# Cross-attention and a routed MLP: rows gathered per token tile, pages in two portions, four row buffers, and the residual added on DVE

### What is the reference?

```python
x = x + xattn(layernorm(x), ctx)
h = layernorm(x)
scores = sigmoid(h @ gate_w.T)
idx = top_k(masked(scores + gate_bias), 8)      # best 4 of 8 groups of 8 experts
w = 2.5 * take(scores, idx) / sum(take(scores, idx))
routed = sum over idx of w * (silu(h @ Wg[e].T) * (h @ Wu[e].T)) @ Wd[e].T
shared = (silu(h @ Sg.T) * (h @ Su.T)) @ Sd.T
out = x + routed + shared
```

### Which lines change?

The token tiles are routed in two portions, of 12 groups and of 4. Each has pages of its own, 448 and 192, so there are 640 pages and 160 steps, and a table of its own. SP loads rows as soon as the first portion's table and row writes are there and attention is done with its memory; after 24 steps it loads the second table and waits for all row writes. A row holds only the 128 values. The results of a step are stored by SP in page order, and POOL gathers the eight results of each token with eight indirect DMAs per token tile, by the row numbers that routing gave, which are kept for all groups; the gathers of a group wait until the steps that hold its pages are stored. DVE combines one tile at a time from four buffers, after a fixed step. There are four buffers of rows to write instead of two. The shared experts start with step 24. The residual is added by DVE when the projection is there, and PE no longer adds x by a product with the identity. The expert steps of ACT and DVE are written out instead of looped.

```diff
 EPS = 1e-5
 GUESS = float(0x5F3759DF)
 TOKENS = NT * P
-PAGES = TOKENS * K // P + E
+PORTIONS = (12, 4)
+PORTION_PAGES = tuple(n * G * K + E for n in PORTIONS)
+PAGES = sum(PORTION_PAGES)
 TC = -(-PAGES // P)
...
-AHEAD = CLEARS - NG
+ROWS_RING = 4
+STEPS = BG
+ITERS = STEPS // 8
+SHARED_FROM = 3
...
-        routed_rows = nc.dram_tensor("routed_rows", [XROWS, RW], F32, kind="Internal").ap()
+        routed_rows = nc.dram_tensor("routed_rows", [XROWS, D], F32, kind="Internal").ap()
         normed_t = nc.dram_tensor("normed_t", [NG * P, G * P], F32, kind="Internal").ap()
         page_words = nc.dram_tensor("page_words", [TC, P], I32, kind="Internal").ap()
-        expert_out = nc.dram_tensor("expert_out", [TOKENS * K, D], F32, kind="Internal").ap()
+        expert_out = nc.dram_tensor("expert_out", [XROWS, D], F32, kind="Internal").ap()
...
+        BACK_STEP = [24 + (12 * (n + 1) + 4) // 5 + 2 for n in range(NT)]
...
-            def load_table():
-                sp.wait_ge(d_tab, 1)
+            def load_table(n, first, last):
+                sp.wait_ge(d_tab, n + 1)
+                wait(sp, s_tab, 16 * n)
                 sp.dma_start(page_words.rearrange("c p -> p c"), t_exp_i[:, :], allow_slow_non_contiguous=True
                              ).then_inc(s_tabw, 16)
-                sp.wait_ge(s_tabw, 16)
-                sp.dma_start(tile_exp[0:1, :],
-                             page_words.rearrange("c p -> (c p)").rearrange("(a n) -> a n", a=1)[:, 0:PAGES]
+                sp.wait_ge(s_tabw, 16 * n + 16)
+                sp.dma_start(tile_exp[0:1, first:last],
+                             page_words.rearrange("c p -> (c p)").rearrange("(a n) -> a n", a=1)[:, first:last]
                              ).then_inc(s_tab, 16)
...
+            def store_rows(j, q):
+                sp.wait_ge(d_by, j + 1)
+                sp.dma_start(expert_out[bass.ds(j * (G * P), G * P), :].rearrange("(u p) d -> p u d", p=P),
+                             ring_y[q % RING]).then_inc(s_yst[q % RING], 16)
...
-            load_table()
+                    if not isinstance(i, int) or 8 * i + q >= 5:
+                        store_rows(8 * i + q - 5, q + 3)
+            load_table(0, 0, PORTION_PAGES[0])
+            sp.wait_ge(d_res, NT)
+            for r in range(ROWS_RING):
+                sp.wait_ge(s_scat[r], 16 * G * K * PORTIONS[0] // ROWS_RING)
+            expert_loads(0, shared=False)
+            with sp.Fori(1, SHARED_FROM) as i:
+                expert_loads(i, shared=False)
+            load_table(1, PORTION_PAGES[0], PAGES)
             sp.wait_ge(s_norm, 16 * NG)
-            sp.wait_ge(a_res, NT)
-            for p in range(2):
-                sp.wait_ge(s_scat[p], 16 * G * K * NG // 2)
-            expert_loads(0, combine=False)
-            with sp.Fori(1, 3) as i:
-                expert_loads(i, combine=False)
-            expert_loads(3)
-            with sp.Fori(4, NG) as i:
+            for r in range(ROWS_RING):
+                sp.wait_ge(s_scat[r], 16 * G * K * NG // ROWS_RING)
+            expert_loads(SHARED_FROM)
...
+            expert_loads(ITERS - 1, shared=False)
+            for j in range(STEPS - 5, STEPS):
+                store_rows(j, j)
...
-            def scatter(i2, p):
-                pool.wait_ge(s_clear[(p + AHEAD) % 2], 16 * (i2 + ((p + AHEAD) // 2 + 1)))
-                pool.wait_ge(d_slots, 2 * i2 + (p + 1))
+            def scatter(g, clears):
+                for n in range(clears - 2, clears):
+                    pool.wait_ge(s_clear[n % 2], 16 * (n // 2 + 1))
+                pool.wait_ge(d_slots, g + 1)
                 pool.sem_inc(g_turn, 1)
...
-            def send(j, r):
-                pool.wait_ge(d_by, j + 1)
-                pool.sem_inc(g_turn, 1)
-                for u in range(G):
-                    nc.gpsimd.indirect_dma_start(
-                        out=expert_out, out_offset=bass.IndirectOffsetOnAxis(ap=idx_ring[r][:, u:u + 1], axis=0),
-                        in_=ring_y[r][:, u, :], in_offset=None, bounds_check=TOKENS * K - 1,
-                        oob_is_err=False).then_inc(s_ysc[r], 16)
-            with pool.Fori(0, BG // 4) as i:
-                for q in range(4):
-                    send(4 * i + q, q)
+                            out=routed_rows, out_offset=bass.IndirectOffsetOnAxis(ap=slots[:, g, u, k:k + 1], axis=0),
+                            in_=rows[r][:, u, :], in_offset=None).then_inc(s_scat[r], 16)
+            def gather(g, steps):
+                for r in range(RING):
+                    pool.wait_ge(s_yst[r], 16 * steps // RING)
+                for u in range(G):
+                    wait(pool, d_fin, G * g + u - (G - 1))
+                    for k in range(K):
+                        nc.gpsimd.indirect_dma_start(
+                            out=back_ring[u][:, k * D:(k + 1) * D], out_offset=None, in_=expert_out[0:steps * G * P, :],
+                            in_offset=bass.IndirectOffsetOnAxis(ap=slots[:, g, u, k:k + 1], axis=0)
+                        ).then_inc(s_back[u], 16)
+            for g in range(NG):
+                scatter(g, g + 3 if g < PORTIONS[0] else g + 5)
+            for g in range(NG):
+                gather(g, 8 * (g + 3 if g < PORTIONS[0] else g + 5))
...
-            def residual_out(t):
-                act.wait_ge(p_proj, t + 1)
-                nc.scalar.activation(xres[:, t * D:(t + 1) * D], PROJ, ACT.Copy).then_inc(a_res, 1)
-            def rows_normed(g, p):
+            def rows_normed(g):
+                r = g % ROWS_RING
                 act.wait_ge(d_xn2, g + 1)
-                for u in range(G):
-                    last = nc.scalar.activation(rows[p][:, u, 0:D], xres[:, bass.ds((G * g + u) * D, D)],
+                wait(act, s_scat[r], 16 * G * K * (g // ROWS_RING))
+                for u in range(G):
+                    last = nc.scalar.activation(rows[r][:, u, :], xres[:, bass.ds((G * g + u) * D, D)],
...
+            def residual(t):
+                dve.wait_ge(p_proj, t + 1)
+                xt = xres[:, bass.ds(t * D, D)]
+                v.tensor_tensor(xt, PROJ, xt, ALU.add).then_inc(d_res, 1)
...
-                    v.max(rows[p][:, u, D:D + K], tmp2[:, u, :])
+                    v.max(places[:, u, :], tmp2[:, u, :])
                 v.tensor_tensor(room[:, :], fresh[:, :], over[:, :], ALU.subtract)
                 drain()
-                v.tensor_scalar(slots[p][:, :, :], rows[p][:, :, D:D + K], -1.0, None, ALU.add).then_inc(d_slots, 1)
+                v.tensor_scalar(slots[:, g, :, :], places[:, :, :], -1.0, None, ALU.add).then_inc(d_slots, 1)
...
-            def table():
+            def next_portion(first):
+                v.memset(room[:, :], 0.0)
+                v.tensor_copy(next_row[:, :], limit[:, :])
+                v.memset(n_rows[:, :], float(first * P))
+                drain()
+            def table(n):
+                wait(dve, s_tabw, 16 * n)
...
+                if three:
+                    residual(s - 3)
+                    drain()
+                    tile_stats(s - 3, (u - 3) % G)
+                    drain()
                 if two:
                     attn_norm(s - 2)
-                if three:
-                    dve.wait_ge(a_res, s - 2)
-                    tile_stats(s - 3, (u - 3) % G)
...
+                    if g - 1 == PORTIONS[0]:
+                        table(0)
+                        next_portion(PORTION_PAGES[0])
...
-            def places(j, lap, q):
-                r = q % RING
-                dve.wait_ge(s_rin[r], 16 * (lap + 1))
-                wait(dve, s_ysc[r], 16 * G * lap)
-                own = own_key[:, bass.ds(j * G, G)].rearrange("p (u a) -> p u a", a=1).to_broadcast([P, G, K])
-                v.tensor_tensor(key_later[:, :, :], rin[r][:, :, D:D + K], own, ALU.is_gt)
-                drain()
-                v.tensor_reduce(key_rk[:, :], key_later[:, :, :], X, ALU.add)
-                drain()
-                v.tensor_tensor(idx_ring[r][:, :], key_rk[:, :], rin[r][:, :, D + K], ALU.add)
-            def scaled(j, r):
+            def scaled(j):
+                r = j % RING
                 dve.wait_ge(p_by, j + 1)
+                wait(dve, s_yst[r], 16 * (j // RING))
                 sc = b_sig[r].rearrange("p b u w -> p (b u) w")[:, :, I:WG1].to_broadcast([P, G, D])
                 v.tensor_tensor(ring_y[r], PY.rearrange("p (u d) -> p u d", d=D), sc, ALU.mult).then_inc(d_by, 1)
...
-            def combine(g, k):
-                dve.wait_ge(s_back[k], 16 * g + 16)
-                parts = back_ring[k]
+            def combine(n):
+                dve.wait_ge(s_back[n % G], 16 * K * (n // G + 1))
+                part = back_ring[n % G]
                 for half in (4, 2, 1):
                     w = half * D
-                    v.tensor_tensor(parts[:, :, 0:w], parts[:, :, 0:w], parts[:, :, w:2 * w], ALU.add)
```

(111 more changed lines are left out.)

140 lines of the change are left out of this document (50 added, 90 removed).

### What does the profiler show before the change?

One profiled execution on the slowest core, in us unless ns is written; L12 is line 12 of the kernel. 1 busy time (PEld: TensorE's weight loads), 2 busy tenths in 40 slices (PEclk: granted clock), 3 DMA queues, 4 the chain that ended last, 5 costly groups with the idle time before them and its releaser, 6 DMA issues.

```text
span 1542.9 us, 36092 instructions
## 1 busy us (share of the span) xinstructions
PE 1188.6 (77%) x11872; PEld 929.2 (60%) x11873; DVE 953.4 (62%) x3039; ACT 629.8 (41%) x1326; POOL 1074.5 (70%) x1112
## 2 busy tenths in 40 slices
PE   6988898888888888720198888788888878888770
PEld 3656666666666666510177666666766666676660
DVE  5468778867777777652055446666666566665553
ACT  4656656656556565310033333333333233333330
POOL 1026777777777777777567777777777777777774
PEclk9999999999999899855599999999999999999895
DMA  9953333333333452123234455555455555555432
GB/s 307 240 139 116 126 125 125 126 125 126 124 126 125 136 170 63 64 63 55 76 106 115 114 163 176 168 170 164 150 150 151 171 170 169 173 172 158 150 118 68
DMA packets 155502, 213.46 MB, mean 138 GB/s; under 512 B 23711, under 2 KB 109096, under 8 KB 150943
## 3 DMA queue, kind: packets, MB, share of 16 engines
q1 hardware_dynamic: 109160, 133.71, 28.8%
q0 software_dynamic: 34816, 69.57, 14.2%
q10 hardware_dynamic: 11414, 8.67, 1.8%
HBM read 93.57 MB, written 122.46 MB: 140 GB/s over the span
## 4 chain that ended last, share of the span: by engine, by line
PE 29%; POOL 20%; DVE 17%; issue 16%; DMA 8%; ACT 6%; DVEq 4%; POOLq 1%; SPq 0%; ACTq 0%
POOL routed_rows L475 15%; PE banks L1328 8%; DMA expert_out<-arena,idx_ring 6%; POOL expert_out L490 6%; DVEq L716 3%; PE banks L1157 3%; PE banks L1177 3%; PE banks L1193 2%; DVE arena L1045 2%; DVE arena L1047 2%; PE banks L1348 2%; DVE arena L1073 2%; PE banks L1338 2%; PE banks L1137 2%; PE banks L1363 2%
## 5 line engine op out<-in xcount | busy, mean ns | idle before, releaser
L490 POOL DMA_INDIRECT expert_out<-arena,idx_ring x576 | 575.1, 998 | 193.4 <-issue 162.5
L475 POOL DMA_INDIRECT routed_rows<-rows,slots x512 | 493.8, 965 | 252.4 <-issue 152.0
L1328 PE MATMUL banks<-wall,arena 128*128 x1152 | 234.2, 351 | 28.3 <-issue 14.2
L1328 PEld LDWEIGHTS banks<-wall,arena 128*128 128x128 f32 x1152 | 192.4, 207 | 63.5 <-issue 63.1
L566 ACT ACTIVATE arena<-banks 77x512 f32<-77x512 f32 x256 | 137.9, 588 | 190.9 <-PE banks L1177 186.3
L663 ACT ACTIVATE arena<-banks 128x512 f32<-128x512 f32 x144 | 86.0, 597 | 285.1 <-PE banks L1319 285.1
L1045 DVE TENSOR_TENSOR arena<-arena,banks 128x352 f32<-128x352 f32 x144 | 74.9, 520 | 178.6 <-ACT arena L669 178.0
L1348 PE MATMUL banks<-ident,arena 128*88 128x128 f32 x576 | 94.9, 289 | 101.7 <-DVE arena L1047 101.7
L1338 PE MATMUL banks<-wall,arena 88*128 x1152 | 163.6, 288 | 0.8 <-ACT arena L676 0.8
L1338 PEld LDWEIGHTS banks<-wall,arena 88*128 88x128 f32 x1152 | 159.0, 206 | 1.4 <-issue 1.2
L778 DVE TENSOR_REDUCE row_min<-banks 128x8 f32<-128x616 f32 x128 | 101.7, 794 | 86.3 <-PE banks L1157 84.1
(11 more groups left out here) (171 smaller groups left out, 1776.5 us busy)
## 6 DMA issues: line engine op xcount, KB each, us to landing
routed_rows<-zeros SPq DMA_DIRECT2D x18, 2192.0 KB, 11.0
arena<-routed_rows SPq DMA_DIRECT2D x144, 274.0 KB
arena<-expert_out SPq DMA_DIRECT2D x16, 1024.0 KB
route_space<-expert_out SPq DMA_DIRECT2D x16, 1024.0 KB
expert_out<-arena,idx_ring POOLq DMA_INDIRECT x576
routed_rows<-rows,slots POOLq DMA_INDIRECT x512
normed_t<-xn_t ACTq DMA_DIRECT2D x16, 256.0 KB
arena<-normed_t SPq DMA_DIRECT2D x16, 256.0 KB
```

The lines of the kernel that those rows point to most:

```text
L475: nc.gpsimd.indirect_dma_start(out=routed_rows, out_offset=bass.IndirectOffsetOnAxis(ap=slots[p][:, u, k:k + 1], axis=0), in_=rows[p][:, u ...
L490: nc.gpsimd.indirect_dma_start(out=expert_out, out_offset=bass.IndirectOffsetOnAxis(ap=idx_ring[r][:, u:u + 1], axis=0), in_=ring_y[r][:, ...
L1328: last = mm(banks[:, u // 2, (u % 2) * WGU:(u % 2 + 1) * WGU], b_xt[:, u * P:(u + 1) * P], wflat[:, bass.ds(ex[u], WST)][:, 0:WGU], start= ...
```

### What were the times without the change?

| what | value |
|---|---|
| time, median of 3 runs | 1541.22 us (1540.0 to 1544.1) |
| the profiled execution's own time | 1544.59 us |
| its span | 1542.9 us |
| PE busy | 1188.6 us (77%) |
| POOL busy | 1074.5 us (70%) |
| DVE busy | 953.4 us (62%) |
| ACT busy | 629.8 us (41%) |
| HBM read, written | 93.57 MB, 122.46 MB |

### Did it help?

Faster: a run takes 3.2% less time than it did.

The changed kernel takes 1491.93 us (median of 4 runs, 1489.09 to 1496.17) where the kernel before takes 1541.51 us (median of 4 runs): a ratio of 0.968 (95% interval 0.965 to 0.971). It is faster by 50 us, about half of the 93.5 us that were forecast.

A forecast was written before the change was run, and what follows sets the result against it. The prediction took GpSimd's queue to bound the kernel: first gather at 772 us, 512 gathers at 1.30 us ending at 1438 us, plus 10 us for the last combine and store, gave 1448 us, range 1422 to 1490 us.

The forecast's parts named there:

- GpSimd sets the time before: Kernel before: GpSimd's 512 row writes end at 759 us, its sends run from 777 to 1527.6 us, 1.30 us each.
- this gap: GpSimd, between the last row writes and the first send: the 18 us without work should be lost.
- attention and routing: Start of the kernel: through at 706 us before, to end near 650 us without DVE's row-write wait and PE's identity product.
- the residual on DVE off the path: DVE during attention: adding the residual there costs no time, since attention has slack against the row writes.
- the product with the identity on TensorE: TensorE during attention: removing it, together with DVE's wait for row writes, lets attention and routing end near 650 us.
- The waits for the two row buffers: DVE during attention: waits for row writes, about once a group, go with four buffers, helping attention end near 650 us.
- The first gather: GpSimd: starts at 772 us, after 24 steps that end at 756 us, loading the second table and storing pages.
- the 24 steps: Expert steps before the first gather: about 4.4 us each, run while GpSimd still writes, ending at 756 us.
- 512 gathers at 1.30 us: GpSimd's queue after 772 us: replaces 576 sends, 83 us less, and ends at 1438 us.
- the 16 added steps: Expert steps, 160 for 144: not on the path while a step stays below 4.6 us.
- The last combine and store: End of the kernel, after the last gather at 1438 us: adds 10 us, giving 1448 us.

### Why the change gained 3.2% and not 6%

The main cause of the gain is that the expert steps start while GpSimd still writes the last rows. With the first load made to wait for all writes again, and all else of the change kept, the kernel took 1569.8 us, 78 us more than the changed kernel's 1491.9 us and 28 us more than the kernel before. The first result of a step moved from 775.7 to 705.6 us, 70.1 us sooner. Since the results no longer leave through GpSimd (before, DVE waited 135 us in all for sends to be through), steps run at TensorE's pace: 4.51 us on average instead of 5.13 us, so that 160 of them take 16.4 us less than 144 did. They end at 1422.7 us where the 144 ended at 1509.1 us, 86.5 us sooner. Of that 38.0 us are given back at the end: 71.8 us lie between the last result and the end of the span, 33.8 us before, because the last four groups of tokens can be gathered only after step 136 and their 128 gathers on GpSimd take 165 us. This leaves 48.5 us, the difference of the spans. What the four row buffers bring by themselves was not tried.

The prediction was 1448 us. Its points, one by one:

- That GpSimd sets the time before held. From 150 us on its 512 row writes and 576 sends filled its queue, but for one gap of 18 us between them and some 16 us of short waits. The forecast said that this gap would go, though its own dates left 13 us of it; it grew to 41 us.
- That attention and routing, which ended at 706 us, would end near 650 us, with the residual on DVE off the path, is the step that failed. By the same operation, the reciprocal of `out_scale`, they ended at 698.7 us, 7 us sooner instead of 56. Two terms were wrong. The residual on DVE was on the path: with the residual given back to TensorE and ScalarE, attention and routing ended at 669.5 us, the first result came at 676.5 instead of 705.6 us, and the kernel took 1475.5 us, 16.4 us less. And the product with the identity on TensorE, whose removal was to help, cost nothing: with the residual on DVE and a product with zeros on TensorE, whose granted clock then was 0.99 instead of 0.96, the kernel took 1493.4 us; so it was neither TensorE's work nor its clock. The waits for the two row buffers (10.3 us in the 300 us that were read) did go, and with the residual given back this and the rest of the change brought 36 of the 56 us. In the changed kernel DVE adds the residual and takes the statistics ahead of the reciprocal that TensorE's projection waits for, 0.74 us in most of the 64 tiles, and DVE was busy for 81% of attention. The Trainium skill, "Perfetto Trace Analysis", section "Optimizing Scalar/DVE Operations", says that where DVE is saturated it may make sense to move work from it to ScalarE. The runs agree, as far as 81% is saturated: the 16.4 us are what the opposite move cost. Whether the residual's own time or its place ahead of the reciprocal counts more was not tried.
- The first gather was put at 772 us. It came at 800.1 us, 28 us later. Routing ended 49 us later than forecast; the 24 steps behind it were through 98 us later, where 106 us were put down, and their last store 3 us after that, where 16 us were put down for the second table and the stores.
- 512 gathers at 1.30 us were to follow, with the 16 added steps not on the path. The price was near; the path was wrong, and this is the second step that failed. A gather takes GpSimd 1.265 us when nothing holds it, as it did with the shared experts left out. But in the changed kernel the gathers follow the steps: they took 688 us, where 648 us would do without waits and 666 us were put down. The prediction let the gathers of only the first and the last of 16 groups of tokens wait for steps; the 13th group waits for the 136th step, and with 165 us of gathers from there on that sets the end. With half of the gathers left out the time fell by 33 us only, and with the shared experts left out, which takes work from the steps and no gather, by 49 us. By the prediction's own dates this wait would hardly have told: 136 steps of 4.6 us from 650 us end at 1276 us, and its queue was to reach the 13th group at 1271 us (772 + 384 x 1.30). It told because the steps began late. A step that carries the shared experts took 4.66 us on average, where 4.4 us were read from the kernel before and 4.6 us set as the limit; steps in which DVE combines took 4.87 us, the others 4.52 us.
- The last combine and store were to add 10 us. They add 5.9 us.

The misses add up: 28 us for the later first gather, 22 us for gathers that wait for steps, and 4 us less at the end make 1448 + 46 = 1494 us, the span of the profiled execution.

### What carries over to other kernels?

When a change takes work off the engine that sets the end, look up which wait would end last next, before the saving is put down in full; here the kernel with 64 DMAs fewer was slower than the one before as long as the steps that feed the gathers started late. Where one engine consumes what another makes in order, check every point at which it waits, not only the first and the last: a wait for 136 of 160 steps with a quarter of the work behind it is a bound of its own. An operation moved to an engine that paces its stretch is not free, even if it takes only 0.28 us: look at what stands behind it in that engine's order, and do not count as a gain what its removal takes from an engine that does not pace.

### What did the runs show of the hardware?

TensorE's granted clock over attention (169 to 547 us, means in which 1.00 is the upper level of 2.4 GHz throughout) did not go with the product that the change removed: it was 0.95 in the kernel before, 0.99 and 1.00 in the two experiments with a product in its place, and 0.96, 0.96, 0.98 and 0.98 in the four kernels without one. What lowered it is not shown. The pace did not go with the clock: with the residual on DVE a group took 39.7 us at 0.96, 39.4 us at 0.98 and 39.45 us at 0.99.

Five writes of zeros of 2 MB each, issued between 522 and 545 us in the changed kernel, fill the DMA engines. The windows of the changed kernel show it, and what follows:

```profile
525.00:535.00 10.00, 9.19 (x149) 6.39 (x142) 8.57 (x45) 4.33 (x9) 7.68 (x8) 1.00 1.02 354
...
565.00:570.00 5.00, 1.34 (x50) 1.08 (x40) 2.30 (x9) 1.56 (x5) 3.78 (x5) 1.00 0.60 77
570.00:575.00 5.00, 2.22 (x8) 1.29 (x7) 0.00 (x0) 0.00 (x0) 3.78 (x5) 0.55 0.38 104
```

The first portion's table, 2.5 KB of single words written at 555.5 us, was through only at 572.2 us, and from about 566 to 574 us TensorE, DVE and ScalarE hardly worked, with no releaser but "issue" at TensorE; that group took 48.9 instead of 39.7 us. It took 42.0 to 46.2 us in the kernels of the five experiments, which have the same 20 such writes in all. That the stall comes from the writes or the table was not tried.

One gather took 1.36 us instead of 0.94 us at 912.1 us, while DVE ran the three additions of a combine (912.0 to 913.5 us). The Trainium skill, "SBUF — State Buffer", section "Terms", says that DVE and GpSimd share a pair of ports, which one of them holds for a whole instruction. The trace agrees in part: all 13 of the 512 gathers that took over 1.2 us ran during such additions, but 14 others that shared 0.8 us or more with them took only 0.94 to 1.17 us.
